# Exchanging two PSUM banks in a fused attention and expert kernel: the odd transform of w against that of c

**Profile.** The page is one execution under the profiler, slowest core; times in us unless marked ns, Lnnn a source line. Parts: engine busy times, 40 slices in busy tenths (PEclk is TensorE's granted clock), DMA queues, the critical chain, the costliest instruction groups (busy, mean ns, idle before and its releaser), DMA issues.

```text
span 1264.8 us, 24406 instructions
## 1 busy us (share of the span) xinstructions
PE 1228.2 (97%) x6522; PEld 1030.2 (81%) x6522; DVE 974.6 (77%) x3383; ACT 973.3 (77%) x1834; POOL 807.4 (64%) x783
## 2 busy tenths in 40 slices
PE   6789999999999999999999999999999999999997
PEld 3377888888888888888888888888888888888886
DVE  5888787787888787888787788778788878787732
ACT  6788877878877878877788887787887787888720
POOL 4776676676676667667667667667666666766620
PEclk9889999999999999999999999999999999999999
DMA  6422101111111111110111110111111111111000
GB/s 196 161 76 68 67 26 68 66 66 42 66 37 54 66 66 58 49 57 34 66 66 66 41 66 25 66 66 66 44 64 41 50 66 66 62 47 59 1 34 34
DMA packets 33903, 76.67 MB, mean 61 GB/s; under 512 B 4304, under 2 KB 10704, under 8 KB 33872
## 3 DMA queue, kind: packets, MB, share of 16 engines
q1 hardware_dynamic: 33872, 76.30, 17.3%
HBM read 59.51 MB, written 16.78 MB: 60 GB/s over the span
## 4 chain that ended last, share of the span: by engine, by line
PE 93%; DVE 2%; ACT 2%; issue 1%; DMA 0%; SPq 0%; DVEq 0%; ACTq 0%
PE bank L433 27%; PE bank L435 27%; PE bank L434 27%; PE bank L443 4%; PE bank L489 4%; PE bank L637 2%; ACT qs L707 0%; PE bank L570 0%; ACT wo_s L707 0%; DVE w L1122 0%; DVE rest L1103 0%; PE bank L551 0%; DMA act_in<-whole_c 0%; PE bank L499 0%; DVE w L1116 0%
## 5 line engine op out<-in xcount | busy, mean ns | idle before, releaser
L433 PE MATMUL bank<-aw_hi,t_hi 128*128 128x288 f32 (+1 forms) x768 | 252.4, 329 | 1.1 <-DVE t_lo L1282 1.1
L435 PE MATMUL bank<-aw_hi,t_lo 128*128 128x288 f32 (+1 forms) x768 | 252.6, 329 | 0.0
L434 PE MATMUL bank<-aw_lo,t_hi 128*128 128x288 f32 (+1 forms) x768 | 252.3, 328 | 0.0
L1053 POOL TENSOR_TENSOR qs<-qs,ke_i 128x512 f32<-128x512 f32 x60 | 77.5, 1292 | 237.6 <-ACT ke_i L881 237.6
L433 PE MATMUL bank<-bt_hi,t_hi 128*128 128x512 f32 x512 | 202.6, 396 | 1.2 <-DVE t_lo L1282 1.1
L435 PE MATMUL bank<-bt_hi,t_lo 128*128 128x512 f32 x512 | 202.6, 396 | 0.0
L434 PE MATMUL bank<-bt_lo,t_hi 128*128 128x512 f32 x512 | 202.6, 396 | 0.0
L433 PEld LDWEIGHTS bank<-aw_hi,t_hi 128*128 128x128 f32 x768 | 144.6, 188 | 14.1 <-issue 1.3
L434 PEld LDWEIGHTS bank<-aw_lo,t_hi 128*128 128x128 f32 x768 | 144.6, 188 | 12.9
L435 PEld LDWEIGHTS bank<-aw_hi,t_lo 128*128 128x128 f32 x768 | 144.6, 188 | 11.5
L707 ACT ACTIVATE ke_r<-bank 64x512 f32<-64x512 f32 x128 | 75.6, 591 | 60.1 <-PE bank L435 58.7
(11 more groups left out here) (149 smaller groups left out, 3457.4 us busy)
## 6 DMA issues: line engine op xcount, KB each, us to landing
xa<-x SPq DMA_DIRECT2D x32, 512.0 KB, 3.2
c<-ctx SPq DMA_DIRECT2D x64, 256.0 KB, 3.5
res<-x SPq DMA_DIRECT2D x32, 512.0 KB, 3.8
out<-y SPq DMA_DIRECT2D x32, 512.0 KB, 2.9
y<-a_rows SPq DMA_DIRECT2D x11, 256.0 KB, 3.1
res<-b_t SPq DMA_DIRECT2D x8, 256.0 KB, 3.3
res<-a_rows SPq DMA_DIRECT2D x5, 256.0 KB, 3.4
y<-b_t SPq DMA_DIRECT2D x4, 256.0 KB, 2.9
```

Of the source, the lines that this page charges most:

```text
L433: nc.tensor.matmul(dst, st[0], mv_[0], start=start, stop=False)
L434: nc.tensor.matmul(dst, st[0], mv_[1], start=False, stop=False)
L435: return nc.tensor.matmul(dst, st[1], mv_[0], start=False, stop=stop)
L1053: tt(qs[:, :], qs[:, :], ke_i[:, s, :], ALU.mult).then_inc(q_terms, 1)
```

**Starting point.**

| | before |
|---|---|
| median of three runs | 1267.25 us (1266.71 to 1269.29) |
| the profiled execution's own time | 1266.65 us |
| its span | 1264.8 us |
| granted TensorE clock, mean | 0.992 |
| TensorE matmul busy | 1228.2 us, 97% |
| VectorE busy | 974.6 us, 77% |
| ScalarE busy | 973.3 us, 77% |
| GpSimd busy | 807.4 us, 64% |
| share of TensorE in the chain that ended last | 93% |

**Reference program.**

```python
def autocorrelation(Q, K, V):            # H = 8 heads, topk = 9, L = 128
    qf, kf = fft(q, axis=2), fft(k, axis=2)
    corr = ifft(qf * conj(kf), axis=2).real
    w, idx = top_k(corr.transpose(0, 1, 3, 2), topk)
    w = softmax(w, axis=-1)
    for i in range(topk):                # sum of shifted values, position clipped at L - 1
        g = minimum(idx[..., i] + pos, L - 1)
        out = out + w[..., i] * take_along_axis(v, g, axis=2)

def ffn(x, A, B, Wr):                    # 64 experts of rank 16, 16 of them chosen for a token
    top_vals, top_idx = top_k(x @ Wr.T, 16)
    G = scatter(softmax(top_vals))
    h = einsum('nd,krd->nkr', x, A)
    return einsum('nkr,kdr->nd', h * G[:, :, None], B) * 2.0

x = x + autocorrelation(layernorm(x), ctx, ctx)    # x, ctx: 32 rows of 128 x 1024
x = x + ffn(layernorm(x), A, B, Wr)
```

**Modification.** The two odd transforms exchange their banks. P_WO now lies in the bank of the first four transposes, P_KO in that of the last four. The odd transform of w waits for the first half of `t_hi` and `t_lo` of its step in place of the second. No instruction is added, removed or reordered.

```diff
@@ -165,7 +165,7 @@
         P_T = bank[3:5]
-        P_KO, P_WO = bank[3], bank[4]
+        P_KO, P_WO = bank[4], bank[3]
         P_WT = P_WE = bank[5]
@@ -666,8 +666,8 @@
                         three(P_WE[:, :], const("even_fwd"), pair(wt_op), True, True).then_inc(we_mm, 1)
                         if ffn:
-                            pe.wait_ge(t_hi, 4 * j + 2 * s + 2)
-                            pe.wait_ge(t_lo, 4 * j + 2 * s + 2)
+                            pe.wait_ge(t_hi, 4 * j + 2 * s + 1)
+                            pe.wait_ge(t_lo, 4 * j + 2 * s + 1)
                         else:
                             after(pe, o_real, v)
```

**Effect.** Change in run time: -0.4%.

The changed kernel takes 1262.51 us (median of six runs, 1261.62 to 1262.88) against 1267.30 us (median of six, 1265.82 to 1269.29) for the kernel before: 4.8 us less, a ratio of 0.996 with a 95% interval of 0.9947 to 0.9973. The profiled execution of the changed kernel took 1262.69 us, its span is 1260.9 us.

A forecast was written before the change was run, and what follows sets the result against it. The prediction took TensorE, busy throughout from 300 to 600 us, to bound the kernel. It summed 0.13 + 0.06 = 0.19 us a row over about 30 rows to 5.6, took 5.2, and forecast 1262.0 us, range 1260.2 to 1265.8.

The forecast's parts named there:

- The main cause: Odd transform of w on TensorE: its weights load late behind the second t_lo; with the exchange it waits for the first half alone.
- The size for a row: TensorE's odd transform of w: 0.13 us lost in the first step, 0.05 to 0.06 in the gated half, 0.19 a row.
- The margin: Odd transform of w: first half of t_lo ends some 0.5 us before the weight load could come, each time.
- a restart lies behind any wait instruction: Rival at the odd transform: the lost 0.13 us follows any wait; nothing won, 1267.5 us; within 0.2% has chance 0.16.
- the second rival: VectorE's second read of the transposes slows TensorE's writing beside it; nothing won, 1267.5 us; within 0.2% has chance 0.16.
- The number of rows: Whole kernel: about 30 rows with both halves gain 0.19 us each, 5.6 us.
- less 0.4 in case the pause stayed in part: Some pause may stay, as the first matmul behind the transposes also takes 0.48 us without a late operand; 5.2 taken.

**Why the prediction was right.**

The prediction was 1262.0 us in a range of 1260.2 to 1265.8, faster with a chance of 0.82; 1262.51 us was measured.

- **The main cause.** TensorE bounds the kernel, and before the change its odd transform of w waited for the second half of `t_lo`, which VectorE finished at 606.19 us in the step looked at, while the weights could have been loaded at 606.04 and were loaded at 606.30. The change makes that transform wait for the first half, which is ready before its weights could be loaded. One row went from 37.52 to 37.33 us, and the kernel from 1267.3 to 1262.5. With the banks exchanged but the old wait kept, the kernel took 1267.5 us and the row 37.52 us: all of the gain comes from the wait. The exchange of banks only allows it: without it the transform would write the bank that holds the second half of the transposes, which VectorE has still to read. No run relaxes the wait without the exchange.
- **The size for a row.** The prediction took 0.13 us for the first step of a row (s = 0) and 0.05 to 0.06 for the gated one (s = 1), 0.19 in all, from distances between matmul starts. Measured were 0.12 and 0.07, 0.20 in all before rounding: with the wait relaxed in the first step alone the row took 37.40 us.
- **The gated step has no gap in front of its first matmul, and still cost.** There the first matmul of the odd transform started on time, 0.23 us behind its predecessor; only the one behind it was late, 0.29 instead of 0.23. The Trainium skill, page "TensorE: Matmul & The Clock Gate", section "Architectural detail: the array is 16× 32×32, not 1× 128×128", says that TensorE's queue can pull a weight load ahead of running matmuls, and that a matmul can begin before its load is done. The trace agrees: the load of the odd transform starts 0.24 us ahead of its matmul when the operand is ready (306.49 and 306.73), beside the matmul before it, and 0.03 ahead when it is late (606.30 and 606.33), so that the matmul begins while its load of 0.19 us still runs.
- **The margin was put too high.** The prediction gave the relaxed wait some 0.5 us of margin in each step, from the end of the first half of `t_lo` to the time at which the weights could be loaded. With the first half computed twice in the changed kernel it came 0.71 us later in a first step and 0.72 in a gated one, and the weights came 0.38 and 0.31 us late: the margin that could be used was 0.33 and 0.41 us. The prediction took half of the 1.28 us of both halves where one takes 0.68, and left out that the load follows VectorE's end by 0.11 us (606.19 to 606.30). It was enough all the same. That kernel lost 0.25 us in a first step and 0.18 in a gated one, and took 1278.3 us; the same extra work in the kernel before, which had no margin, took it to 1313.3 us.
- **The rivals.** They were that a restart lies behind any wait instruction, or that VectorE's second read of the transposes slows TensorE's writes beside it. The changed kernel executes the same number of waits at the same place and goes through them at full pace. In its steady rows the second read (until 306.64) is over when the odd transform begins at 306.73, so the changed kernel alone doesn't answer the second rival. With the first half computed twice the two did overlap, VectorE reading until 308.35 and TensorE writing from 307.90, and the matmul at 308.21 was followed by the next after 0.23 us, the full pace.
- **The number of rows was too high.** The prediction took 0.19 us times about 30 rows, written as 5.6 us (the product is 5.7), less 0.4 in case the pause stayed in part. In the steady rows the pause went entirely. But only the 27 rows from 154 us on gained at the full rate, 5.3 us. In the two rows ahead of them there was little to win: the first step of the one had no pause before the change (matmuls at 78.37, 78.61 and 78.84), that of the other 0.03 us. In the first gated step of all, the changed kernel won 0.49 us at the odd transform (98.83 - 97.63 = 1.20 us from the last matmul of the even transform to the last of the odd one became 99.89 - 99.18 = 0.71) and waited 0.7 us for the low part of an expert weight that VectorE was still preparing, where the kernel before had waited 0.2. From that step to the row at 154 us the gain is 0.08 us (58.28 to 58.20), and behind the steady rows it is 0.09 (97.93 to 97.84): about 5.5 us in all.
- **What is left between 5.5 us and the 4.8 measured.** The 4.8 us has a 95% interval of 3.4 to 6.7 us (from the ratio of 0.9947 to 0.9973), so the two don't contradict each other. In the pair of profiles the difference is 3.9 us, because the changed kernel started up 1.57 us more slowly. The relaxed wait has no part in that. 1.19 us of it were there at the first matmul behind the first transposes of expert work (76.61 against 75.42 us), ahead of the first relaxed wait. Another 0.37 arose between that matmul and the wait, where the matmuls of the changed kernel started 0.43 us apart until 79.32 and those of the kernel before until 77.28. Between 70 and 80 us the granted clock was 0.52 in the changed kernel and 0.62 in the one before. Three profiles whose kernels don't differ up to that first matmul reached it at 75.81, 76.13 and 76.61 us, and with the banks alone exchanged it came at 75.28: the start-up varies by itself, and why it does stays open.

**What to carry to other kernels.**

When the bounding engine is marked busy throughout, look at the distance between the starts of equal instructions: the pauses of 0.06 and 0.13 us here appear in no list of the waits of TensorE's matmuls, which is empty between 160 and 1165 us, yet one or the other in each step of this kernel's 27 steady rows makes 5.3 of 1267 us, 0.4%. Where a buffer is shared in time with something written in halves, give the earliest next user the half that is finished first, and check that the later half has a user that comes late anyway. The gain ends where the operand is ready in time; it is bounded by the delay that was there, and any slack above it is worth nothing until another engine grows slower. When you work out such a slack, count the time from the end of the one engine to the load of the other, 0.11 us here.

**What the runs showed of the hardware.**

A late operand has two prices on TensorE. One is the wait itself. The other is the weight load that couldn't run ahead: it starts 0.03 to 0.05 us ahead of its matmul instead of 0.24, and the next matmul comes 0.29 to 0.31 us later instead of 0.23.

Together they come to a simple sum in these traces. The lateness of the load is counted from the start of the matmul before it, beside which it starts when its operand is ready, and the time lost is what the next two matmuls take above two full-pace distances (0.47 us):

| step | load late, us | lost, us |
|---|---|---|
| kernel before, gated step | 0.18 | 0.05 |
| wait relaxed in the first step alone, gated step | 0.19 | 0.07 |
| kernel before, first step | 0.26 | 0.13 |
| changed kernel with the first half of `t_lo` computed twice, gated step | 0.31 | 0.18 |
| the same, first step | 0.38 | 0.25 |
| kernel before with the same doubling, first step | 0.99 | 0.86 |

In all six the time lost is the lateness less 0.12 or 0.13 us. A load that is late costs before its matmul is, and beyond that the delay passes through one to one.

The first matmul behind the transposes keeps its 0.48 us and a distance of 0.32 to the next (304.55 and 304.87) in the changed kernel too. It isn't the pause that this change removes, and no run here shows its cause.
